# Making attention masks on ScalarE and VectorE instead of GpSimd, in a cross-attention and expert layer on one Trainium2 core

## The chip, the core and the metric

The kernel runs on one core of a Trainium2 chip. Its engines have an instruction queue each: TensorE (PE in the profile, and PEld for its weight loads), VectorE (DVE), ScalarE (ACT), GpSimd (POOL) and SyncE (SP), which only starts transfers. The metric is the time of one execution on the device in microseconds (us), as the median of some runs.

## The reference, cut to what matters

The layer is a cross attention with compressed queries and keys, followed by a mixture of experts. What concerns the change is the mask: a query with id `s` may look at the keys `s - 8` to `s`, all others get -1e30.

```python
x = x + xattn(layernorm(x), ctx_2048, itok, W_kvc, W_dq, ...)   # 8 batches of 512 tokens, 1024 wide
x = x + ffn(layernorm(x), ...)                                  # 32 experts, 8 for each token

# in xattn
kv_c = kv @ W_kvc                    # 1024 -> 256
q_c = q @ W_dq                       # 1024 -> 384
...
k_ids = jnp.arange(lk)[None, None, :]                 # 0 .. 511
qs = seg_id[:, :, None]
good = (k_ids <= qs) & (k_ids >= qs - LOOKBACK)       # LOOKBACK = 8
scores = jnp.where(good[:, None, :, :], scores, NEG)  # NEG = -1e30
attn = jax.nn.softmax(scores, axis=-1)
```

## The kernel before, in words

The program has four stages one behind the other, each a block in which every engine has its own program: `compress`, `attend`, `project_and_route` and `run_experts`. The engines of a block meet only in semaphores, and the next block begins when all five programs have ended. All f32 products are done in three passes: each operand is split into a high part (rounded, made by ScalarE) and a low part (the difference, made by VectorE in `low_part`, L67), and `split_product` issues high x high, high x low and low x high (L60 to L62).

`compress` works through 8 batches of 512 tokens, with one loop trip for a batch. The weights are loaded and split first (`split`, L258 and L361). For a batch, x is loaded (L171, four transfers on SyncE's queue), VectorE takes its moments (L372 to L380: the last of them adds epsilon to the variances, a 128x4 operation), ScalarE takes the square root (L252), and VectorE normalises x in place with four instructions of 128x1024 (`normalise`, L387). TensorE then turns x, 128 columns at a time (L313); ScalarE copies each turned piece from PSUM to SBUF as its high part (`evacuate`, L256), and VectorE makes the low part (L392). The context is loaded as a whole (L186, L195; its buffer first holds W_kvc, so the first load waits for that split) and turned the same way, without moments. Three products give the compressed queries, two the compressed keys, and a small one with W_kr the rotary keys; each is evacuated by ScalarE (L276) and VectorE (L408), and SyncE stores them in DRAM (L208).

The order on each queue is written out by hand, and a batch's trip prepares the next: VectorE's trip (L405) does product 0, four context pieces, product 1, four more, then moments and normalise of the next x, products 2 and 3, five pieces of the next x, product 4, the last three pieces and the rotary keys. TensorE has the same order: the transposes of the next x stand between the products 3 and 4 and wait for its normalisation (L308).

The masks of all batches are made by GpSimd in the same stage (L215 to L244), in a loop that waits for no other engine except at its start, where ids and keys must be in. For each batch it makes five passes over 128 x 4 x 512 values: key minus id, that clipped to -8 to 0, the difference of the two, its square, and min(square, 1) times -1e30 in bf16. A wait follows each pass. The batch's mask then goes to DRAM (L238). Behind the loop GpSimd starts three transfers that blank parts of the output, of x1n and of the expert table (L239 to L242), and waits for all.

Of the kernel before, what the change touches and what calls it, by code (L numbers as in the profile page):

```python
# [11 lines left out]
ALU = mybir.AluOpType  # L12
ACT = mybir.ActivationFunctionType
AX_X = mybir.AxisListType.X
ds = bass.ds

P = 128
BANK = 512

B, L, D = 8, 512, 1024  # L20
# [83 lines left out]
def compress(nc, x, ctx_in, itok, W_dq, W_kvc, W_kr, ident_in, cos_in, sin_in, keys_in, pads_in, qcT, kvcT, krT, masks,  # L104
# [5 lines left out]
    with ExitStack() as ctx:  # L110
# [12 lines left out]
        stats, mv = mem.sb("stats", [P, LT, 2, 6]), mem.sb("mv", [P, LT, 2])  # L123
        var, sd, rstd = (mem.sb(n, [P, LT]) for n in ("var", "sd", "rstd"))
        ids_i, ids, keys = mem.sb("ids_i", [P, TT], I32), mem.sb("ids", [P, TT]), mem.sb("keys", [P, L])
        off, inside = mem.sb("off", [P, LT, L]), mem.sb("inside", [P, LT, L])
        mask, zeros = mem.sb("mask", [P, LT, L], BF16), mem.sb("zeros", [P, D])
        tp = mem.bank("tp", TPB)
        prod = mem.bank("prod", PB)
# [21 lines left out]
        stored = mem.sem("stored")  # L151
        qc_stored, qc_free = mem.sem("qc_stored"), mem.sem("qc_free")
        out_free = mem.sem("out_free")
        keys_in_ok, mask_at, mask_out, blanked = (mem.sem(n) for n in ("keys_in", "mask_at", "mask_out", "blanked"))
        block = ctx.enter_context(nc.Block())

        def tokens(src, start, n=LT):
# [55 lines left out]

        @block.gpsimd
        def _(pool):  # L215
            done = [0]

            def link(instruction):
                done[0] += 1
                instruction.then_inc(mask_at, 1)  # L220
                pool.wait_ge(mask_at, done[0])

            link(pool.memset(zeros[:], 0.0))
            pool.wait_ge(keys_in_ok, 32)
            link(pool.tensor_copy(ids[:], ids_i[:]))
            shape = [P, LT, L]
            for b in range(B):


                of_token = ids[:, b * LT:(b + 1) * LT].unsqueeze(2).broadcast_to(shape)  # L230
                link(pool.tensor_tensor(off[:], keys[:].unsqueeze(1).broadcast_to(shape), of_token, ALU.subtract))
                link(pool.tensor_scalar(inside[:], off[:], 0.0, float(-LOOKBACK), ALU.min, ALU.max))
                link(pool.tensor_tensor(off[:], inside[:], off[:], ALU.subtract))
                link(pool.tensor_tensor(inside[:], off[:], off[:], ALU.mult))
                if b:
                    pool.wait_ge(mask_out, b * 16)
                link(pool.tensor_scalar(mask[:], inside[:], 1.0, NEG, ALU.min, ALU.mult))
                pool.dma_start(masks[b], mask[:]).then_inc(mask_out, 16)  # L238
            pool.dma_start(out[T:T + P, :], zeros[:]).then_inc(blanked, 16)  # L239
            pool.dma_start(x1n[T:T + P, :], zeros[:]).then_inc(blanked, 16)  # L240
            pool.dma_start(table.rearrange("(n p) c -> n (p c)", p=P),
                           pads_in.broadcast_to([SLOTS // P + 1, 2 * P])).then_inc(blanked, 16)  # L242
            pool.wait_ge(mask_out, B * 16)
            pool.wait_ge(blanked, 48)  # L244

        @block.scalar
        def _(act):
            act.dma_start(ids_i[:], itok.rearrange("b (t p) -> p (b t)", p=P), allow_slow_non_contiguous=True).then_inc(keys_in_ok, 16)
            act.dma_start(keys[:], keys_in).then_inc(keys_in_ok, 16)
            def deviation(b):  # L250
                act.wait_ge(var_ok, b + 1)
                act.activation(sd[:], var[:], ACT.Sqrt).then_inc(sd_ok, 1)  # L252

            def evacuate(b, n):
                act.wait_ge(tp_ok, b * NT + n + 1)
                act.activation(xT[n // DC][0][:, n % DC, :], tp[n % TPB][:], ACT.Copy).then_inc(tp_hi, 1)  # L256

            def split(k):  # L258
                (hi, _), whole = pieces[k]
                act.wait_ge(w_in[k], 32 if k == 3 else 16)  # L260
                act.activation(hi, whole, ACT.Copy).then_inc(w_hi, 1)

            split(0)
            split(1)
            deviation(0)
            split(2)
            split(3)
            for n in range(DC):
                evacuate(0, n)

            def trip(b, ahead):
                def product(m, dst):
                    act.wait_ge(prod_ok, b * NM + m + 1)
                    if m in (0, QCC):
                        act.wait_ge(qc_free if m == 0 else out_free, b + 1)
                    act.activation(dst, prod[m % PB][:], ACT.Copy).then_inc(prod_hi, 1)  # L276

                product(0, qc[0][:, 0, :])
                for n in range(CTX_FIRST):
                    evacuate(b, DC + n)  # L280
                product(1, qc[0][:, 1, :])
                for n in range(CTX_FIRST, DC):
                    evacuate(b, DC + n)
                if ahead:
                    deviation(b + 1)
                product(2, qc[0][:, 2, :])
                product(QCC, kvc[0][:, 0, :])
                if ahead:
                    for n in range(X_FIRST):
                        evacuate(b + 1, n)  # L290
                product(QCC + 1, kvc[0][:, 1, :])
                if ahead:
                    for n in range(X_FIRST, DC):
                        evacuate(b + 1, n)
                act.wait_ge(prod_ok, b * NM + NM)
                rope_swap(act, swapped, prod[(NM - 1) % PB]).then_inc(swap_ok, 1)
                act.wait_ge(turned_ok, b + 1)
                act.activation(kr[0][:], turned[:], ACT.Copy).then_inc(prod_hi, 1)

            trips(act, trip)  # L300
# [56 lines left out]
        def _(dve):  # L357
# [45 lines left out]
            dve.wait_ge(consts_in, 32)  # L403

            def trip(b, ahead):  # L405
                def product(m, lo, hi):
                    dve.wait_ge(prod_hi, b * NM + m + 1)
                    low_part(dve, lo, prod[m % PB][:], hi).then_inc(prod_done, 1)  # L408

                def compressed(m):  # L410
                    product(m, qc[1][:, m, :], qc[0][:, m, :])

                def compressed_ctx(m):
                    product(QCC + m, kvc[1][:, m, :], kvc[0][:, m, :])

                compressed(0)
                for n in range(CTX_FIRST):
                    evacuate(b, DC + n)
                compressed(1)
                for n in range(CTX_FIRST, DC):  # L420
                    evacuate(b, DC + n)
                if ahead:
                    moments(b + 1)
                    normalise(b + 1)
                compressed(2)
                compressed_ctx(0)
                if ahead:
                    for n in range(X_FIRST):
                        evacuate(b + 1, n)
                compressed_ctx(1)  # L430
                if ahead:
                    for n in range(X_FIRST, DC):
                        evacuate(b + 1, n)

                dve.wait_ge(swap_ok, b + 1)
                dve.tensor_tensor(turned[:], prod[(NM - 1) % PB][:], cos[:], ALU.mult).then_inc(turn_ok, 1)
                dve.tensor_tensor(swapped[:], swapped[:], sin[:], ALU.mult).then_inc(turn_ok, 1)
                dve.wait_ge(turn_ok, b * 2 + 2)
                dve.tensor_tensor(turned[:], turned[:], swapped[:], ALU.add).then_inc(turned_ok, 1)
                dve.wait_ge(prod_hi, b * NM + NM)  # L440
                low_part(dve, kr[1][:], turned[:], kr[0][:]).then_inc(prod_done, 1)
# [492 lines left out]
def project_and_route(nc, x, wo_copy, W_gate, ident_in, before_in, numbers_in, outT, out, x1n, table, tile_table):  # L934
    PIECE = 2
    with ExitStack() as ctx:
# [27 lines left out]
        logit_ps, count_ps = misc[0][:, 0:E], misc[1][:, 0:2 * E]  # L964

        names = ("consts_in", "wo_hi", "wo_lo", "split_hi", "split_lo", "acc_ok", "x1_ok",
                 "stat_ok", "mv_ok", "var_ok", "sd_ok", "rstd_ok", "xn_ok", "xn_out", "tp_ok", "tp_out", "logit_ok",
                 "logit_out", "top_ok", "top_at_ok", "top_f_ok", "chosen_ok", "member_ok", "ntop_ok", "w8_ok", "winv_ok",
                 "entry_w", "entry_n", "count_ok", "rank_ok", "picked_ok", "place_ok", "slot_f_ok", "slot_ok", "scattered",
                 "count_out", "chain", "dve_at", "pool_at", "table_ok", "x1_out", "tile_out")  # L970
# [205 lines left out]
        def _(dve):  # L1176
# [15 lines left out]
            def norm(t, i):  # L1192
                buf = x1[i % 2]
                dve.wait_ge(sem["x1_ok"], t * 2 + 2)
                for n in range(2):
                    o = dve.bn_stats(stats[:, n, :], buf[:, n * BANK:(n + 1) * BANK])
                o.then_inc(sem["stat_ok"], 1)
                dve.wait_ge(sem["stat_ok"], t + 1)
                dve.sem_inc(sem["dve_at"], 1)
                dve.bn_aggr(mv[:], stats[:].rearrange("p a s -> p (a s)")).then_inc(sem["mv_ok"], 1)  # L1200
                dve.wait_ge(sem["mv_ok"], t + 1)
                dve.tensor_scalar(var[:], mv[:, 1:2], EPS, None, ALU.add).then_inc(sem["var_ok"], 1)
                dve.wait_ge(sem["sd_ok"], t + 1)
                dve.reciprocal(rstd[:], sd[:]).then_inc(sem["rstd_ok"], 1)
                dve.wait_ge(sem["rstd_ok"], t + 1)
                if not is_first(t):
                    dve.wait_ge(sem["xn_out"], t * 16)
                    dve.wait_ge(sem["tp_ok"], t * 2)
# [510 lines left out]
```

## Time and profile before

| | |
|---|---|
| median of 3 runs | 7086.44 us (7081.53 to 7095.41) |
| profiled execution, span | 7087.6 us (no other time of it is listed) |
| PE busy | 6791.9 us (96%) |
| DVE busy | 3785.7 us (53%) |
| ACT busy | 2574.5 us (36%) |
| POOL busy | 2802.3 us (40%) |
| `compress` in the trace | 0 to 412.2 us |

The span runs from the first to the last instruction. Busy shares are averages over four stages with different limits, so a stage has to be looked at by itself: the stretch tables give the busy time of each engine between two times, the granted TensorE clock (1.00 is full speed) and the DMA engines' share. A timeline row gives start, duration, engine and line, what is written and read, and in brackets the idle time in front of it with what ended it.

### The profile page before, as it was taken

What the parts mean: (1) busy time and instruction counts of PE and PEld (TensorE: products, weight loads), DVE (VectorE), ACT (ScalarE), POOL (GpSimd) and SP (SyncE); (2) the same over time, 40 slices, a digit from 0 to 9 for tenths busy, and PEclk for the clock granted to TensorE, in tenths of its full rate; (3) what the DMA queues carried; (4) which work ended last, traced back from release to release, by engine and by line L of the source; (5) the groups of instructions that cost most, each with busy time, mean ns of one, the idle gap of its engine ahead of it and who ended that gap; (6) DMA issues with size and microseconds to landing.
All of it is one profiled execution on the core that took longest, in us unless ns stands there. A gap on an engine that the chain in (4) does not pass through costs nothing.

```text
span 7087.6 us, 126293 instructions
## 1 busy us (share of the span) xinstructions
PE 6791.9 (96%) x33628; PEld 5780.4 (82%) x33629; DVE 3785.7 (53%) x6626; ACT 2574.5 (36%) x4490; POOL 2802.3 (40%) x2655
## 2 busy tenths in 40 slices
PE   4989999999999989999699999999999999999999
PEld 4867777777777768888699999999999999999998
DVE  7657777777777763444444344444344343444442
ACT  2345555555555552222223233232233232332221
POOL 8122223232222312333444445444545454554443
PEclk8999999999999999999899999999999999999999
DMA  3652322323223233333345555455455454555453
GB/s 136 216 188 88 115 94 104 115 82 115 99 100 115 81 122 107 109 111 104 113 110 128 111 131 136 105 125 115 109 131 131 109 131 109 131 135 131 108 119 72
DMA packets 563462, 831.25 MB, mean 117 GB/s; under 512 B 218304, under 2 KB 364353, under 8 KB 563266
## 3 DMA queue, kind: packets, MB, share of 16 engines
q1 hardware_dynamic: 292450, 537.33, 21.9%
q0 software_dynamic: 110016, 292.17, 19.4%
q10 hardware_dynamic: 160928, 0.91, 1.3%
q8 instruction: 35, 0.57, 0.0%
q14 instruction: 33, 0.27, 0.0%
HBM read 589.49 MB, written 250.09 MB: 118 GB/s over the span
## 4 chain that ended last, share of the span: by engine, by line
PE 43%; DMA 2%; DVE 2%; issue 2%; ACTq 1%; ACT 1%; DVEq 0%; SPq 0%; POOL 0%; POOLq 0%
PE d_gate L60 5%; PE d_gate L62 5%; PE d_gate L61 5%; PE d_up L61 4%; PE d_up L62 4%; PE d_up L60 4%; PE d_yps L60 4%; PE d_yps L62 4%; PE d_yps L61 4%; DMA d_raw<-in_L_ffn_down_proj 2%; PE d_hturn L1546 1%; DVE d_w_lo L67 1%; ACT d_w_hi L1461 1%; ACTq L1370 1%; DVE d_xT_lo L67 1%
## 5 line engine op out<-in xcount | busy, mean ns | idle before, releaser
L1421 POOL DMA_INDIRECT d_x<-x1n,d_rows x1088 | 1121.6, 1031 | 357.2 <-issue 318.1
L1431 POOL DMA_INDIRECT out_rows<-d_y,d_slots x272 | 469.2, 1725 | 1487.1 <-issue 850.0
L60 PE MATMUL d_gate<-d_w_hi,d_xT_hi 128*128 x2176 | 764.3, 351 | 66.7 <-DVE d_xT_lo L67 64.8
L62 PE MATMUL d_gate<-d_w_hi,d_xT_lo 128*128 x2176 | 740.3, 340 | 0.0
L61 PE MATMUL d_gate<-d_w_lo,d_xT_hi 128*128 x2176 | 740.1, 340 | 0.0
L62 PE MATMUL d_up<-d_w_hi,d_xT_lo 128*128 x2176 | 736.8, 339 | 0.0
L60 PE MATMUL d_up<-d_w_hi,d_xT_hi 128*128 x2176 | 736.8, 339 | 0.0
L61 PE MATMUL d_up<-d_w_lo,d_xT_hi 128*128 x2176 | 736.8, 339 | 0.0
L1477 ACT ACTIVATE d_xT_hi<-d_turned 128x512 fp32r<-128x512 f32 x544 | 313.8, 625 | 938.4 <-PE d_up L62 511.5
L60 PE MATMUL d_yps<-d_w_hi,d_hT_hi 128*128 x1632 | 648.1, 397 | 1.3 <-DVE d_hT_lo L67 1.3
L62 PE MATMUL d_yps<-d_w_hi,d_hT_lo 128*128 x1632 | 642.3, 394 | 0.0
L61 PE MATMUL d_yps<-d_w_lo,d_hT_hi 128*128 x1632 | 641.6, 393 | 0.0
L1642 DVE TENSOR_TENSOR d_inner<-d_silu,d_up 128x384 f32<-128x384 f32 x272 | 150.4, 553 | 907.8 <-PE d_up L62 588.9
L1601 DVE STREAM_TRANSPOSE d_turned<-d_x 128x1024 f32<-128x1024 f32 x272 | 338.8, 1246 | 458.9 <-issue 329.6
L757 ACT ACTIVATE b_probs<-b_probs,b_nmax 128x512 f32<-128x512 f32 x512 | 371.1, 725 | 484.2 <-DVE b_nmax L826 478.2
L603 POOL CAST b_uq_hi<-b_uq_raw 128x384 fp32r<-128x384 f32 x128 | 64.8, 506 | 1084.1 <-PE b_proj L62 1084.1
L1504 ACT ACTIVATE d_silu<-d_gate 128x384 f32<-128x384 f32 x272 | 133.6, 491 | 931.6 <-PE d_gate L62 927.9
L60 PEld LDWEIGHTS d_gate<-d_w_hi,d_xT_hi 128*128 128x128 f32 x2176 | 411.5, 189 | 74.1 <-issue 73.9
L1058 POOL DMA_INDIRECT table<-c_entry,c_slot x256 | 247.8, 968 | 551.3 <-DVE c_slot L1255 475.6
L1615 DVE TENSOR_SCALAR d_y<-d_yps,d_slots 128x512 f32<-128x512 f32 x272 | 203.9, 750 | 480.7 <-PE d_yps L62 480.5
L826 DVE CUSTOM_DVE_ANT_0 b_probs<-b_scores,b_mask 128x512 f32<-128x512 f32 x512 | 351.1, 686 | 155.2 <-PE b_scores L673 148.4
L60 PE MATMUL c_acc<-c_wo_hi,c_oT_hi 128*128 128x512 f32 x1024 | 405.8, 396 | 20.5 <-DVE c_wo_lo L67 20.2
(241 smaller groups left out, 16268.1 us busy)
## 6 DMA issues: line engine op xcount, KB each, us to landing
d_raw<-in_L_ffn_gate_proj SPq DMA_DIRECT2D x62, 768.0 KB, 5.1
d_raw<-in_L_ffn_up_proj SPq DMA_DIRECT2D x62, 768.0 KB, 5.0
d_raw<-in_L_ffn_down_proj SPq DMA_DIRECT2D x62, 768.0 KB, 6.5
outT<-b_out SPq DMA_DIRECT2D x129, 256.0 KB, 2.0
c_raw<-outT SPq DMA_DIRECT2D x128, 256.0 KB, 5.0
b_uq_raw<-in_L_xattn_W_uq SPq DMA_DIRECT2D x32, 768.0 KB, 4.5
b_qc_hi<-qcT_hi SPq DMA_DIRECT2D x32, 768.0 KB, 4.3
b_qc_lo<-qcT_lo SPq DMA_DIRECT2D x32, 768.0 KB, 5.7
```

Source lines behind the costliest of these rows:

```text
L60: pe.matmul(out, lhsT_hi, rhs_hi, start=start, stop=False)
L61: pe.matmul(out, lhsT_hi, rhs_lo, start=False, stop=False)
L62: return pe.matmul(out, lhsT_lo, rhs_hi, start=False, stop=stop)
L757: act.activation(probs[i][:, t, :], probs[i][:, t, :], ACT.Exp, bias=nmax[:, i, t:t + 1], scale=-1.0, accum_out=rsum[:, i, t:t + 1]).then_ ...
L826: dve.tensor_tensor_reduce(probs[i][:, t, :], s_ps[t % SB][:], mask[odd][:, t, :], -SCALE, 3e38, ALU.add, ALU.min, nmax[:, i, t:t + 1]).th ...
L1058: pool.indirect_dma_start(table, bass.IndirectOffsetOnAxis(slot[i % 2][:, k:k + 1].bitcast(U32), 0), entry[i % 2][:, k, :], None).then_inc ...
L1421: pool.indirect_dma_start(xg[i % 2][:, n, :], None, x1n.rearrange("t (a d) -> (t a) d", a=QUARTERS), bass.IndirectOffsetOnAxis(rows[i][:, ...
L1431: pool.indirect_dma_start(out, bass.IndirectOffsetOnAxis(slots[i][:, 0:1].bitcast(U32), 0), y[i % 2][:], None, compute_op=ALU.add).then_in ...
L1477: act.activation(xT[0][:, half, :], turned[:, half, :], ACT.Copy).then_inc(x_hi, 1)
L1601: dve.transpose(turned[:].rearrange("p c (n q) -> p c n q", q=BLOCK), xg[i % 2][:].rearrange("p n (c j) -> p c n j", j=BLOCK)).then_inc(x_ ...
L1615: dve.tensor_scalar(y[i % 2][:, BANK:D], y_ps[1][:], slots[i][:, 1:2].bitcast(F32), None, ALU.mult).then_inc(y1_out, 1)
L1642: dve.tensor_tensor(inner[:], silu[:], u_ps[:, 0:M], ALU.mult).then_inc(inner_ok, 1)
```

## The change

ScalarE makes `|key - id + 4|` for each of the four 128-token pieces of a batch, as an activation `Abs` with the bias `4 - id`, behind its first four context evacuations (`distances`). VectorE makes the mask from it in one pass, `(distance > 4.5) * -1e30` in bf16 (`penalties`), behind its context pieces and in front of the moments of the next x. GpSimd keeps the making of `4 - id`, the blank transfers, which now come first, and the mask transfers, one for each batch when VectorE has made it. In `project_and_route` three semaphores of VectorE become one counter.

```diff
-        off, inside = mem.sb("off", [P, LT, L]), mem.sb("inside", [P, LT, L])
+        away = mem.sb("away", [P, LT, L])
...
         @block.gpsimd
         def _(pool):
-            done = [0]
-
-            def link(instruction):
-                done[0] += 1
-                instruction.then_inc(mask_at, 1)
-                pool.wait_ge(mask_at, done[0])
-
-            link(pool.memset(zeros[:], 0.0))
+            pool.memset(zeros[:], 0.0).then_inc(ids_ok, 1)
             pool.wait_ge(keys_in_ok, 32)
-            link(pool.tensor_copy(ids[:], ids_i[:]))
-            shape = [P, LT, L]
-            for b in range(B):
-
-
-                of_token = ids[:, b * LT:(b + 1) * LT].unsqueeze(2).broadcast_to(shape)
-                link(pool.tensor_tensor(off[:], keys[:].unsqueeze(1).broadcast_to(shape), of_token, ALU.subtract))
-                link(pool.tensor_scalar(inside[:], off[:], 0.0, float(-LOOKBACK), ALU.min, ALU.max))
-                link(pool.tensor_tensor(off[:], inside[:], off[:], ALU.subtract))
-                link(pool.tensor_tensor(inside[:], off[:], off[:], ALU.mult))
-                if b:
-                    pool.wait_ge(mask_out, b * 16)
-                link(pool.tensor_scalar(mask[:], inside[:], 1.0, NEG, ALU.min, ALU.mult))
-                pool.dma_start(masks[b], mask[:]).then_inc(mask_out, 16)
+            pool.tensor_scalar(ids[:], ids_i[:], -1.0, LOOKBACK / 2, ALU.mult, ALU.add).then_inc(ids_ok, 1)
+            pool.wait_ge(ids_ok, 2)
             pool.dma_start(out[T:T + P, :], zeros[:]).then_inc(blanked, 16)
             pool.dma_start(x1n[T:T + P, :], zeros[:]).then_inc(blanked, 16)
             pool.dma_start(table.rearrange("(n p) c -> n (p c)", p=P),
                            pads_in.broadcast_to([SLOTS // P + 1, 2 * P])).then_inc(blanked, 16)
+            for b in range(B):
+                pool.wait_ge(mask_ok, b + 1)
+                pool.dma_start(masks[b], mask[:]).then_inc(mask_out, 16)
             pool.wait_ge(mask_out, B * 16)
             pool.wait_ge(blanked, 48)
...
         # ScalarE
+            def distances(b):
+
+                if not isinstance(b, int) or b:
+                    act.wait_ge(mask_ok, b)
+                for t in range(LT):
+                    i = act.activation(away[:, t, :], keys[:], ACT.Abs, bias=ids[:, ds(b * LT + t, 1)])
+                i.then_inc(away_ok, 1)
...
             for n in range(DC):
                 evacuate(0, n)
+            act.wait_ge(ids_ok, 2)
...
                 product(0, qc[0][:, 0, :])
                 for n in range(CTX_FIRST):
                     evacuate(b, DC + n)
+                distances(b)
                 product(1, qc[0][:, 1, :])
...
         # VectorE
+                def penalties():
+
+                    dve.wait_ge(away_ok, b + 1)
+                    if not isinstance(b, int) or b:
+                        dve.wait_ge(mask_out, b * 16)
+                    dve.tensor_scalar(mask[:], away[:], LOOKBACK / 2 + 0.5, NEG, ALU.is_gt, ALU.mult).then_inc(mask_ok, 1)
...
                 for n in range(CTX_FIRST, DC):
                     evacuate(b, DC + n)
+                penalties()
                 if ahead:
                     moments(b + 1)
                     normalise(b + 1)
...
         # project_and_route, VectorE
-                o.then_inc(sem["stat_ok"], 1)
-                dve.wait_ge(sem["stat_ok"], t + 1)
+                o.then_inc(sem["norm_at"], 1)
+                dve.wait_ge(sem["norm_at"], t * 3 + 1)
...
-                dve.reciprocal(rstd[:], sd[:]).then_inc(sem["rstd_ok"], 1)
-                dve.wait_ge(sem["rstd_ok"], t + 1)
+                dve.reciprocal(rstd[:], sd[:]).then_inc(sem["norm_at"], 1)
+                dve.wait_ge(sem["norm_at"], t * 3 + 3)
```

## Rows read from the trace of the kernel before

**Rows 1.** The head of the profile page: the span.
```profile
span 7087.6 us, 126293 instructions
```

**Rows 2.** Stretches between first products: length, busy per engine (instructions), clock, DMA share, GB/s.
```profile
0.00:62.64 62.64, 7.32 (x32) 6.57 (x34) 44.89 (x32) 12.53 (x16) 41.66 (x18) 0.94 0.43 135
62.64:119.08 56.44, 39.69 (x191) 33.25 (x191) 38.02 (x40) 11.46 (x23) 54.67 (x16) 0.82 0.35 136
119.08:179.48 60.40, 39.92 (x190) 32.83 (x191) 50.03 (x44) 14.87 (x28) 58.82 (x16) 0.83 0.38 139
179.48:220.46 40.98, 38.41 (x191) 31.66 (x191) 32.08 (x44) 14.48 (x28) 26.59 (x11) 0.96 0.75 202
220.46:257.66 37.20, 36.68 (x191) 30.30 (x191) 24.20 (x44) 14.12 (x28) 0.00 (x0) 1.00 0.70 257
...
369.16:412.20 43.04, 32.70 (x158) 26.87 (x158) 13.59 (x21) 12.73 (x23) 0.00 (x0) 0.94 0.25 100
```

**Rows 3.** Waits, 0 to 420 us: us in total, times, the longest.
```profile
PE a_tp L313 <- DVE a_x_raw L387: 82.2, 3, 48.4
```

**Rows 4.** VectorE in order of time: start and duration in us first.
```profile
16.72 1.76 DVE L67 TENSOR_TENSOR a_wdq_lo<-a_qc_hi,a_wdq_hi 128x1536 fp32r<-128x1536 f32 x1 [16.58 <-ACT a_wdq_hi L261]
...
25.40 1.50 DVE L380 TENSOR_SCALAR a_var<-a_mv 128x4 f32<-128x4 f32 x1
...
27.39 20.90 DVE L387 TENSOR_SCALAR a_x_raw<-a_x_raw,a_mv,a_rstd 128x1024 f32<-128x1024 f32 x4
...
52.11 4.71 DVE L67 TENSOR_TENSOR a_wkr_lo<-a_swapped,a_wkr_hi 128x256 fp32r<-128x256 f32 x1
...
279.62 0.17 DVE L380 TENSOR_SCALAR a_var<-a_mv 128x4 f32<-128x4 f32 x1
...
280.28 2.98 DVE L387 TENSOR_SCALAR a_x_raw<-a_x_raw,a_mv,a_rstd 128x1024 f32<-128x1024 f32 x4
```

**Rows 5.** GpSimd in order of time.
```profile
21.00 0.21 POOL L225 CAST a_ids<-a_ids_i 128x32 f32<-128x32 int32 x1 [19.14 <-DMA a_keys<-in_keys]
...
26.96 4.51 POOL L233 TENSOR_TENSOR a_off<-a_inside,a_off 128x2048 f32<-128x2048 f32 x1
```

**Rows 6.** TensorE in order of time.
```profile
57.48 3.68 PE L313 MATMUL a_tp<-a_ident,a_x_raw 128*128 128x128 f32 x16 [5.44 <-DVE a_xT_lo L67]
...
134.78 2.45 PE L313 MATMUL a_tp<-a_ident,a_ctx_raw 128*128 128x128 f32 x16 [2.78 <-DVE a_ctxT_lo L67]
...
194.36 3.18 PE L313 MATMUL a_tp<-a_ident,a_ctx_raw 128*128 128x128 f32 x16 [1.97 <-DVE a_ctxT_lo L67]
...
282.65 0.39 PE L61 MATMUL a_prod<-a_ctxT_lo,a_wkvc_hi 128*128 128x512 f32 x1
282.88 0.39 PE L62 MATMUL a_prod<-a_ctxT_hi,a_wkvc_lo 128*128 128x512 f32 x1
283.40 2.72 PE L313 MATMUL a_tp<-a_ident,a_x_raw 128*128 128x128 f32 x20
```

**Rows 7.** ScalarE in order of time, batch 4.
```profile
264.00 2.06 ACT L256 ACTIVATE a_ctxT_hi<-a_tp 128x512 fp32r<-128x512 f32 x4
270.66 0.60 ACT L276 ACTIVATE a_qc_hi<-a_prod 128x512 fp32r<-128x512 f32 x1 [4.60 <-PE a_prod L62]
```

**Rows 8.** A stretch of batch 2; columns as in rows 2.
```profile
196.00:198.00 2.00, 2.00 (x10) 1.90 (x9) 2.00 (x5) 1.49 (x3) 1.91 (x2) 0.50 0.00 0
```

**Rows 9.** Transfers issued from 0 to 420 us: count, KB each, median us to landing.
```profile
a_x_raw<-in_x SPq DMA_DIRECT2D x32, 512.0 KB, 6.7
a_ctx_raw<-in_ctx SPq DMA_DIRECT2D x8, 2048.0 KB, 7.6
...
table<-in_pad_entries POOLq DMA_DIRECT2D x1, 1025.0 KB, 19.8
```

**Rows 10.** The same, from 200 to 230 us.
```profile
a_x_raw<-in_x SPq DMA_DIRECT2D x4, 512.0 KB, 14.4
```

**Rows 11.** A stretch of the start; columns as in rows 2.
```profile
20.00:40.00 20.00, 0.00 (x0) 0.00 (x0) 19.61 (x19) 2.31 (x3) 18.57 (x6) 1.00 0.01 4
```

More of the change, by code:

```diff
@@ L153, in compress @@
         out_free = mem.sem("out_free")
-        keys_in_ok, mask_at, mask_out, blanked = (mem.sem(n) for n in ("keys_in", "mask_at", "mask_out", "blanked"))
+        keys_in_ok, ids_ok, mask_out, blanked = (mem.sem(n) for n in ("keys_in", "ids_ok", "mask_out", "blanked"))
+        away_ok, mask_ok = mem.sem("away_ok"), mem.sem("mask_ok")
         block = ctx.enter_context(nc.Block())
@@ L966, in project_and_route @@
         names = ("consts_in", "wo_hi", "wo_lo", "split_hi", "split_lo", "acc_ok", "x1_ok",
-                 "stat_ok", "mv_ok", "var_ok", "sd_ok", "rstd_ok", "xn_ok", "xn_out", "tp_ok", "tp_out", "logit_ok",
+                 "norm_at", "var_ok", "sd_ok", "xn_ok", "xn_out", "tp_ok", "tp_out", "logit_ok",
                  "logit_out", "top_ok", "top_at_ok", "top_f_ok", "chosen_ok", "member_ok", "ntop_ok", "w8_ok", "winv_ok",
@@ L1196, in norm @@
                     o = dve.bn_stats(stats[:, n, :], buf[:, n * BANK:(n + 1) * BANK])
-                o.then_inc(sem["stat_ok"], 1)
-                dve.wait_ge(sem["stat_ok"], t + 1)
+                o.then_inc(sem["norm_at"], 1)
+                dve.wait_ge(sem["norm_at"], t * 3 + 1)
                 dve.sem_inc(sem["dve_at"], 1)
-                dve.bn_aggr(mv[:], stats[:].rearrange("p a s -> p (a s)")).then_inc(sem["mv_ok"], 1)
-                dve.wait_ge(sem["mv_ok"], t + 1)
+                dve.bn_aggr(mv[:], stats[:].rearrange("p a s -> p (a s)")).then_inc(sem["norm_at"], 1)
+                dve.wait_ge(sem["norm_at"], t * 3 + 2)
                 dve.tensor_scalar(var[:], mv[:, 1:2], EPS, None, ALU.add).then_inc(sem["var_ok"], 1)
                 dve.wait_ge(sem["sd_ok"], t + 1)
-                dve.reciprocal(rstd[:], sd[:]).then_inc(sem["rstd_ok"], 1)
-                dve.wait_ge(sem["rstd_ok"], t + 1)
+                dve.reciprocal(rstd[:], sd[:]).then_inc(sem["norm_at"], 1)
+                dve.wait_ge(sem["norm_at"], t * 3 + 3)
                 if not is_first(t):
```

## The prediction

> **What bounds the kernel now.** The page gives a span of 7087.6 us [rows 1]; it shows no other time for the profiled execution, and the median of the three runs, 7086.44 us, lies 1.2 us below it, less than the 14 us between those runs. So I work in the span and move the difference to the median. I first cut the trace at the starts of the first product of each batch [rows 2]: the mask work belongs to the first stage, which ends at 412.2 us, and the rest (7087.6 - 412.2 = 6675 us) is not touched, except that three semaphores of one engine become one counter there, with as many waits as before: 0 us. In the first stage the reader is to see two regimes. While GpSimd is busy (batches 0 to 2) a batch takes 56.44, 60.40 and 40.98 us, and TensorE is busy for about 40 us of it; with GpSimd at 0.00 a batch takes 37.20 us and TensorE is busy for 36.68. Batches 3 to 6 together take 369.16 - 220.46 = 148.70 us, four times that.
>
> What ends last in the slow batches is in the waits: TensorE waits 82.2 us in three pieces for VectorE's normalised x (L387) [rows 3]. Then VectorE in order of time [rows 4]: the four normalise instructions of batch 0 take 20.90 us, those of batch 5 take 2.98. The 128x4 addition ahead of them takes 1.50 against 0.17, and the subtraction for W_kr on only 256 columns takes 4.71 where 1536 columns took 1.76 before GpSimd's passes began. GpSimd's passes lie back to back over these instructions, one of 4.51 us over the start of normalise [rows 5]. I read it so: a VectorE instruction that reads and writes SBUF waits out a whole GpSimd pass; those that read PSUM don't.
>
> **Start to the first product of batch 0, now 62.64 us.** The addition shrinks from 1.50 to 0.17, so normalise begins at 27.39 - 1.33 = 26.06 and ends at 29.04 with 2.98. VectorE then splits W_kvc, 2048 columns, at the rate of the undisturbed 1536 in 1.76: 2.35, to 31.4, and W_kr in 0.4, to 31.8. TensorE's 32 transposes start at 29.2; at the low clock 16 take 3.68 [rows 6], so they end at about 36.5; from their end to the product it was 62.64 - (57.48 + 3.68) = 1.48. The first product starts at 38.0: **24.6 us gained**. The bounds are 37 (the clock is up earlier) and 40.
>
> **Batches 0 to 6.** Each falls to the 37.20 us of an undisturbed batch plus what the change adds. ScalarE gets four activations of 128x512 behind its first four context evacuations. Four of that size take 2.06 us there, and the idle time behind them, ahead of the next product, is 4.60 us [rows 7]: nothing, and even at 1 us each they would fit. VectorE gets one pass, 128x2048 f32 to bf16, in front of moments and normalise. No such shape is in the trace. Normalise is the same operation on f32: 0.745 us for 1024 columns (2.98 / 4), of which 0.17 is fixed (the 128x4 addition), so 0.17 + 2 x 0.575 = 1.32; the lower end is 1.1. The upper end is the subtraction's one element at a time, 1.76 x 2048 / 1536 = 2.35. I take 1.3, by the nearer operation. The Trainium skill, "VectorE: DVE Perf Modes", section "The perf-mode tier table", gives 1227 ns for 2048 f32 elements in such an operation, and 2293 ns without its doubling; seven batches would then pay 8.6 us, or 16.1.
>
> Is the pass on the path? In an undisturbed batch the last product ahead of the transposes of the next x starts its last matmul at 282.88 and the next would follow 0.23 later (as this one did behind the one before), but the transposes start at 283.40 [rows 6], behind normalise's end at 280.28 + 2.98 = 283.26 [rows 4]. TensorE already waits 0.3 us, so nothing covers the pass: it is paid in full, in the seven batches that prepare another. In batch 7 nothing waits. VectorE has idle time ahead of product 1, but the pass stands behind it in the queue. The pass's own waits (ScalarE's distances, the transfer of the previous mask) are satisfied some 5 and 30 us earlier.
>
> So: 56.44 + 60.40 + 40.98 + 148.70 = 306.5 us become 7 x (37.2 + 1.3) = 269.5: **37.0 us gained**, the pass's 9.1 already paid. With the start, 61.6.
>
> **Two debits.** First the clock. Each batch now has a TensorE stall of 0.3 + 1.3 = 1.6 us. After a stall of 1.97 us in batch 2 the granted clock fell to 0.50 [rows 6, 8] and the 16 transposes took 3.18; the batch lost 40.98 - 37.20 = 3.78, so 1.8 beyond the stall. Another stall, of 2.78 us in batch 1, was followed by transposes of 2.45 us, much less of a loss. So one stall of two, both longer than 1.6 us; I take one in four for the shorter ones, 1.8 x 7 / 4 = 3 us; the bounds are 0 and 12.6.
>
> Second, the blanking. GpSimd's three blank transfers move from behind the passes to about 21.3 us, when the keys are in and the ids converted [rows 5]; the mask transfers then follow in the same queue, one per batch, and nothing but the same mask buffer waits for them. The table's transfer took 19.8 us to land, and x loads issued under it took 14.4 instead of 6.7 [rows 9, 10]. It will be issued some 1.5 us later, behind the other two, at about 22.7, and land at up to 42.5. Under it falls the context load that SyncE issues when W_kvc is split, at 31.4; alone it takes 7.6, with the 7.7 that x lost 15.3, so 46.7. TensorE wants it at 38.0 + 5.5 (24 matmuls at 0.23) = 43.5: **3 us lost**; the bounds are 0 and 5. The next x load, issued at 36.5, is wanted at about 56 and has the room.
>
> Sum: 61.6 - 3 - 3 = 55.6. Span 7032.0; from the median 7086.44 - 55.6 = 7030.8, say 7031.
>
> **Rivals.**
> *The pass runs at one element at a time.* 7 x (2.35 - 1.3) = 7.4 us more: 7038. For it: the output is bf16, which no row shows. Against: the sources and the operation are those of normalise. 12%.
>
> *The clock falls at every stall.* 7 x 1.8 = 12.6 instead of 3, or the context load holds longer: 7040. For it: the stall is as regular as the loop. Against: of the two stalls seen, the longer one cost little. 14%.
>
> *VectorE is slowed by transfers, not by GpSimd.* Then nothing is gained, and the pass costs 9.1: 7096, which is +0.13%. Against: in 20 to 40 us the DMA share is 0.01 [rows 11], and normalise of batch 0 takes 20.90 there. 4%.
>
> *Slower: the clock never recovers within a batch.* A batch's TensorE work, 36.68 us, would at half clock take up to 36.7 us more; seven batches lose 257 against 61.6 gained: 7282. It decides from 61.6 / 7 = 8.8 us of low-clock loss a batch. For it: a stall now recurs in every batch. Against: after the fall in batch 2 the whole batch lost only 1.8 to it, and the batches with stalls of 16 us still had a mean clock of 0.82. 3%. The Trainium skill, "TensorE: Matmul & The Clock Gate", Part 1, says that the gate follows how busy the array has lately been; by that rule a stall may cost the clock, but an array busy for the other 37 us of a batch gets it back.
>
> **How the numbers follow.** The forecast has 67%; its own range, from the bounds of the start (-1 to +2), the pass (1.1 to 1.5), the clock (0 to 7) and the load (0 to 5), is 7023 to 7038. The first two rivals end at 7038 and 7040, or 7047 together. With the run-to-run scatter the 8-in-10 range is 7016 to 7046. A measurement of this kernel can tell about 0.2% (14 us) from no change; all but the last two rivals pass that, so faster 0.93; the transfer rival is within it, with a little for mixtures: 0.04; slower 0.03.
>
> **What the new profile would show.** Right: the four normalise instructions of every batch near 3 us; GpSimd nearly idle in the first stage; the first product at 38 us; batches of 38.5 us with a wait of TensorE for normalise of about 1.6 us in each; the stage's end near 357. The pass's own row decides 1.3 against 2.35; the granted clock behind each of these stalls decides the second rival; the landing of the first context load and a wait of TensorE for it in batch 0 decide the 3 us. I am wrong if normalise stays long without GpSimd, if ScalarE's activations make its next product late, or if the time after the first stage moves.

## The result, and the profile after

The changed kernel takes 7032.04 us (median of 4 runs, 7025.78 to 7045.5) against 7090.92 us for the kernel before (4 runs, 7081.53 to 7096.92): a ratio of 0.9922, 95% interval 0.9908 to 0.9936. The span of its profiled execution is 7033.0 us against 7087.6. The forecast was 7031 us for the median and 7032.0 for the span. The total agrees to 1 us, but not because each step did: two of its terms missed by 3 and 5 us in opposite directions.

The changed kernel's trace, cut at the first products as in [rows 2] (length, busy time of PE, PEld, DVE, ACT and POOL with instructions, clock, DMA share, GB/s):

```profile
0.00:36.71 36.71, 5.72 (x33) 5.40 (x34) 19.41 (x32) 12.21 (x16) 3.54 (x10) 1.00 0.90 207
36.71:83.22 46.51, 39.73 (x190) 32.77 (x191) 22.94 (x41) 14.12 (x27) 0.56 (x1) 0.93 0.54 194
83.22:121.59 38.37, 36.72 (x190) 30.30 (x191) 25.23 (x45) 16.55 (x32) 0.53 (x1) 1.00 0.56 205
...
275.01:313.21 38.20, 36.66 (x190) 30.31 (x191) 25.24 (x45) 16.62 (x32) 0.53 (x1) 1.00 0.56 208
313.21:356.34 43.13, 32.68 (x158) 26.87 (x158) 14.72 (x22) 15.18 (x27) 0.53 (x1) 0.93 0.28 112
356.34:7033.00 6676.66, 6486.59 (x32108) 5526.27 (x32108) 3509.68 (x6269) 2452.58 (x4267) 2621.19 (x2597) 0.99 0.42 114
```

The stage ends at 356.3 us instead of 412.2; that is 55.9 us. The rest of the kernel is 1.3 us longer than the 6675.40 us it took before, which makes the 54.6 us of the span; no run shows a cause for the 1.3, and the nine other profiles of this case scatter by more in that part (from the first product of the second stage on they take 6654 to 6667 us). So the change is that of the first stage, and it divides by the starts of the first products:

| stretch | before | after | gained |
|---|---|---|---|
| start to the first product | 62.64 | 36.71 | 25.9 |
| batch 0 | 56.44 | 46.51 | 9.9 |
| batch 1 | 60.40 | 38.37 | 22.0 |
| batch 2 | 40.98 | 38.36 | 2.6 |
| batches 3 to 6 | 148.70 | 153.26 | -4.6 |

Batches 0 to 2 gain, batches 3 to 6, where GpSimd had already been done before the change, lose 1.15 us each, and batch 0 stands 8 us above its neighbours.

VectorE after, in order of time: start, duration, what ran, as in [rows 4].

```profile
26.05 2.98 DVE L382 TENSOR_SCALAR a_x_raw<-a_x_raw,a_mv,a_rstd 128x1024 f32<-128x1024 f32 x4
28.94 2.28 DVE L67 TENSOR_TENSOR a_wkvc_lo<-a_ctx_raw,a_wkvc_hi 128x2048 fp32r<-128x2048 f32 x1
31.14 0.42 DVE L67 TENSOR_TENSOR a_wkr_lo<-a_swapped,a_wkr_hi 128x256 fp32r<-128x256 f32 x1
...
61.50 1.22 DVE L406 TENSOR_SCALAR a_mask<-a_away 128x2048 bf16<-128x2048 f32 x1
62.63 4.84 DVE L367 BATCH_NORM_STATS2 a_stats<-a_x_raw 128x6 f32<-128x512 f32 x8
```

Normalise of batch 0 takes 2.98 us instead of 20.90, the split of W_kr 0.42 instead of 4.71, and the new pass 1.22, straight in front of the moments. TensorE after, in order of time, with the wait in brackets:

```profile
29.13 5.72 PE L308 MATMUL a_tp<-a_ident,a_x_raw 128*128 128x128 f32 x32 [29.13 <-DVE a_x_raw L382]
...
47.55 3.67 PE L308 MATMUL a_tp<-a_ident,a_ctx_raw 128*128 128x128 f32 x16 [5.11 <-DMA a_ctx_raw<-in_ctx]
...
110.10 2.72 PE L308 MATMUL a_tp<-a_ident,a_x_raw 128*128 128x128 f32 x20 [1.23 <-DVE a_x_raw L382]
```

Two waits are to be seen: 1.23 us for normalise, which recurs in every batch, and 5.11 us in batch 0, for the first context load. The transfers issued from 0 to 62 us tell why that load is late (count, KB each, median us to landing; the context row holds two loads, the late one and the next):

```profile
a_ctx_raw<-in_ctx SPq DMA_DIRECT2D x2, 2048.0 KB, 12.4
table<-in_pad_entries POOLq DMA_DIRECT2D x1, 1025.0 KB, 19.5
```

The table's transfer was issued at 22.8 us and landed at 42.3; the context load, issued at 31.3, got through behind it. Two stretches, one under the table's transfer and one behind it, show the DMA engines as busy in both, but moving little in the first (the last two columns are DMA share and GB/s):

```profile
29.00:31.00 2.00, 1.87 (x9) 1.91 (x10) 2.00 (x2) 0.60 (x1) 0.00 (x0) 1.00 1.06 76
43.00:45.00 2.00, 0.00 (x0) 0.00 (x0) 0.69 (x1) 0.17 (x1) 0.00 (x0) 1.00 1.03 424
```

### The profile page after: what moved, and what is told of

It reads as the page before. It is cut to its first block, busy times and chain, and to the rows that moved or that the text cites. A ratio compares the mean times of both kernels' runs of the same rounds, so it can differ in the third digit from the quotient of the medians.

```text
span 7033.0 us, 126395 instructions
## 1 busy us (share of the span) xinstructions
PE 6784.8 (96%) x33628; PEld 5773.2 (82%) x33629; DVE 3718.2 (53%) x6634; ACT 2593.5 (37%) x4522; POOL 2629.0 (37%) x2615
## 4 chain that ended last, share of the span: by engine, by line
PE 43%; DMA 2%; DVE 2%; issue 1%; ACTq 1%; ACT 1%; DVEq 1%; SPq 0%; POOL 0%; POOLq 0%
PE d_gate L60 5%; PE d_gate L62 5%; PE d_gate L61 5%; PE d_up L61 5%; PE d_up L60 5%; PE d_up L62 5%; PE d_yps L60 5%; PE d_yps L62 4%; PE d_yps L61 4%; DMA d_raw<-in_L_ffn_down_proj 2%; PE d_hturn L1549 1%; ACT d_w_hi L1464 1%; DVE d_w_lo L67 1%; ACTq L1373 1%; DVE d_xT_lo L67 1%
## 5 line engine op out<-in xcount | busy, mean ns | idle before, releaser
L60 PE MATMUL d_gate<-d_w_hi,d_xT_hi 128*128 x2176 | 763.4, 351 | 69.1 <-DVE d_xT_lo L67 67.4
L60 PE MATMUL d_up<-d_w_hi,d_xT_hi 128*128 x2176 | 736.8, 339 | 0.0
L60 PE MATMUL d_yps<-d_w_hi,d_hT_hi 128*128 x1632 | 648.3, 397 | 1.3 <-DVE d_hT_lo L67 1.3
L60 PEld LDWEIGHTS d_gate<-d_w_hi,d_xT_hi 128*128 128x128 f32 x2176 | 410.7, 189 | 76.2 <-issue 76.0
L60 PE MATMUL c_acc<-c_wo_hi,c_oT_hi 128*128 128x512 f32 x1024 | 405.6, 396 | 20.6 <-DVE c_wo_lo L67 20.4
```

The costliest lines, as they stand in the source:

```text
L60: pe.matmul(out, lhsT_hi, rhs_hi, start=start, stop=False)
```

## The experiments

The first product of the second stage (L60, with W_qr) starts 14.7 us after the end of the first stage before the change and 14.5 after it. It is a mark that shows a change of the first stage without the scatter of the whole, 11 to 20 us between runs of one kernel.

| kernel | first product of the second stage | time, us |
|---|---|---|
| before | 426.87 | 7090.92 (4 runs) for the changed kernel; 7089.58 (9 runs) and 7086.42 (1) for the others |
| changed | 370.88 | 7032.04 (4 runs) |
| blanking later | 365.01 | 7029.21 (5) |
| pass early | 363.74 | 7025.68 (4) |
| both | 354.25 | 7019.38 (5) |
| GpSimd's passes back, first try | 466.61 | 7133.98 (1) |
| GpSimd's passes back, second try | 435.66 | 7091.73 (1) |
| pass twice | 389.18 | 7049.52 (1) |
| GpSimd memsets | 380.21 | 7042.47 (1) |
| table out of SBUF | 364.39 | 7022.23 (1) |

**Is it GpSimd's passes? Putting them back, first try.** The theory is that nothing but the passes on GpSimd made VectorE slow.

```diff
             # in front of the loop that stores the masks, on GpSimd
+            for b in range(B):
+                of_token = ids[:, b * LT:(b + 1) * LT].unsqueeze(2).broadcast_to(shape)
+                link(pool.tensor_tensor(off[:], keys[:].unsqueeze(1).broadcast_to(shape), of_token, ALU.add))
+                link(pool.tensor_scalar(off[:], off[:], 0.0, float(-LOOKBACK), ALU.min, ALU.max))
+                link(pool.tensor_tensor(off[:], off[:], off[:], ALU.subtract))
+                link(pool.tensor_tensor(off[:], off[:], off[:], ALU.mult))
+                link(pool.tensor_scalar(spare[:], off[:], 1.0, NEG, ALU.min, ALU.mult))
```

> The changed kernel with five GpSimd passes for each batch, of the shapes of before, on spare buffers that nobody reads; masks are still made by ScalarE and VectorE. Theory (a VectorE instruction between SBUF tensors waits out a whole GpSimd pass): normalise of the first batches takes 15 to 21 us again, the passes over some 180 us cost as before, and with the mask pass on VectorE as well the span is 7090 to 7105. Rival (the gain came from somewhere else, such as the transfers' new order): normalise stays at 3 us, and the span at 7033.

Measured: 7133.98 us, far above both. Normalise was long again (17.52 and 14.03 us), but my edit had added a wait of its own, as VectorE's row for the mask of batch 1 shows:

```profile
194.51 1.23 DVE L423 TENSOR_SCALAR a_mask<-a_away 128x2048 bf16<-128x2048 f32 x1 [56.90 <-DMA masks<-a_mask]
```

The store of mask 0 stood on GpSimd's queue behind all the passes, and the next mask pass waited 56.90 us for the buffer. The run says nothing on the size; it shows what a queue costs when a store that somebody needs is put behind work that nobody needs.

**The second try**, with the first two stores between the passes:

```diff
             for b in range(B):
+                if b in (3, 5):
+                    store(b // 2 - 1)
                 of_token = ids[:, b * LT:(b + 1) * LT].unsqueeze(2).broadcast_to(shape)
...
+            for b in range(2, B):
+                store(b)
```

> The five GpSimd passes for each batch again, on spare buffers that nobody reads, but with the stores of masks 0 and 1 placed between them (ahead of the passes of batch 3 and 5), so that no mask pass waits for a store queued behind passes. Theory (VectorE's instructions between SBUF tensors wait out GpSimd passes, and that alone is what the change removed): normalise of batches 0 to 2 takes 14 to 21 us, TensorE waits 16 to 30 us for each, no wait for a mask store is left, and the span is 7090 to 7105: that of before plus the pass. Rival (part of the gain came from the transfers' order): the span stays well under 7090.

VectorE in this kernel, in order of time:

```profile
27.80 17.52 DVE L404 TENSOR_SCALAR a_x_raw<-a_x_raw,a_mv,a_rstd 128x1024 f32<-128x1024 f32 x4
45.23 5.68 DVE L67 TENSOR_TENSOR a_wkvc_lo<-a_ctx_raw,a_wkvc_hi 128x2048 fp32r<-128x2048 f32 x1
50.83 2.10 DVE L67 TENSOR_TENSOR a_wkr_lo<-a_swapped,a_wkr_hi 128x256 fp32r<-128x256 f32 x1
...
88.83 14.96 DVE L404 TENSOR_SCALAR a_x_raw<-a_x_raw,a_mv,a_rstd 128x1024 f32<-128x1024 f32 x4
```

7091.73 us: the gain is gone. No mask pass waits for a store. The mark stands at 435.66, 8.8 us behind the kernel before. That this is about seven mask passes is chance: against the kernel before the start is 4.1 us shorter (58.50 us), batches 0 and 1 are 1.9 and 0.0 longer, batch 2 is 6.6 longer (47.62 us; its mask pass lies beside GpSimd's last pass and takes 5.81 us), and only batches 3 to 6, behind the last GpSimd pass, pay 1.1 each for the mask pass. Passes on buffers that nobody reads bring the whole loss back, so it was not the masks' data, their transfers or the order of the transfers that cost the time before, but GpSimd at work beside VectorE.

**What of GpSimd's work holds VectorE up?** This kernel has memsets in place of the passes: GpSimd writes SBUF, and reads nothing.

```diff
+            for n in range(38):
+                pool.memset(spare[:], 0.0).then_inc(passed, 1)
+                pool.wait_ge(passed, n + 1)
```

> The changed kernel with 38 GpSimd memsets of 128x2048 on a spare buffer, one behind the other, from the blank transfers to about 95 us: GpSimd writes SBUF and reads none. If any GpSimd work on SBUF holds up VectorE: normalise of batch 0 grows from 2.98 to 6 to 10 us, and the subtractions for W_kvc and W_kr grow from 2.28 and 0.42 by up to 1.8 each. If only GpSimd's reading holds up instructions with two SBUF inputs: normalise grows, the two subtractions stay. If bandwidth is shared: all grow by one ratio.

VectorE, then GpSimd over the same stretch:

```profile
26.12 8.66 DVE L387 TENSOR_SCALAR a_x_raw<-a_x_raw,a_mv,a_rstd 128x1024 f32<-128x1024 f32 x4
34.70 2.27 DVE L67 TENSOR_TENSOR a_wkvc_lo<-a_ctx_raw,a_wkvc_hi 128x2048 fp32r<-128x2048 f32 x1
36.90 0.41 DVE L67 TENSOR_TENSOR a_wkr_lo<-a_swapped,a_wkr_hi 128x256 fp32r<-128x256 f32 x1
```

```profile
23.68 12.84 POOL L228 MEMSET a_spare<- 128x2048 f32 x6
```

Normalise (one SBUF input, f32, 0.745 us for 1024 columns) grew from 2.98 to 8.66; the two subtractions (two SBUF inputs) stayed at 2.27 and 0.41, though memsets ran beside them. In the kernel before and in the second try, where GpSimd also reads, both kinds grew. So the second case is shown, and the ratios, 2.9 and 1.0, rule out that all share a bandwidth. That the two take turns, whole instructions at a time, is what the numbers fit: the six memsets took 12.84 us where the next twelve, from 38 to 61 us, took 22.35, so 1.86 each and 11.2 for six: GpSimd lost 1.7 us to the four normalise pieces, and they 5.7 to it. The Trainium skill, "SBUF — State Buffer", section "Who interferes with whom", states this rule: a VectorE instruction in a two-port mode and a GpSimd instruction exclude each other for the whole instruction, while a VectorE instruction with two SBUF inputs is in the way only of a GpSimd instruction that reads SBUF. This trace agrees on both halves (8.66 against 2.98; 2.27 against 2.28).

**The late context load.** The three blank transfers are moved behind the store of mask 0:

```diff
-            pool.dma_start(out[T:T + P, :], zeros[:]).then_inc(blanked, 16)
-            ...   # and the two others
             for b in range(B):
                 pool.wait_ge(mask_ok, b + 1)
                 pool.dma_start(masks[b], mask[:]).then_inc(mask_out, 16)
+                if b == 0:
+                    ...   # the three transfers
```

> The changed kernel with the three blank transfers moved from the start to behind the first mask transfer. Theory (the table's transfer holds back the first context load, and the stall drops the clock): TensorE's wait of 5.1 us for the context goes, batch 0 takes 38.4 us instead of 46.5, and the span falls by about 8 us to 7025. Rival (the context load is late because it is issued behind the split of W_kvc, whatever else is in flight): batch 0 stays near 46 us and the span near 7033.

The wait for the context is gone. Batch 0 fell from 46.51 to 39.94 us, and the mark by 5.9 us, not 8. The 1.6 us that batch 0 still stands above 38.37 lie in its beginning, as the clock column of these stretches shows:

```profile
37.12:39.12 2.00, 2.00 (x5) 1.60 (x6) 0.00 (x0) 0.00 (x0) 0.00 (x0) 0.55 1.02 420
39.12:41.12 2.00, 2.00 (x7) 1.53 (x7) 0.00 (x0) 0.00 (x0) 0.00 (x0) 0.59 1.04 416
41.12:43.12 2.00, 2.00 (x10) 1.67 (x9) 0.00 (x0) 0.00 (x0) 0.00 (x0) 1.00 1.00 403
```

In this run the clock stood at about half, 1.2 GHz, for the first four microseconds of the product; in the changed kernel's it is 1.00 from 37 to 41 us. The work in front is the same in both (32 transposes behind the first normalise, then a pause of 1.87 and 1.86 us), and the kernel with both edits below, which has this edit too, shows 1.00 there, so this is a difference between executions, not one of the edit. In the mark there are also a start 0.4 us later and a batch 1 that is 0.3 us longer. The times, 7029.21 against 7032.04, can't be told apart by their intervals (ratios 0.9904 to 0.9931 and 0.9908 to 0.9936); the trace shows the effect.

**Why does 1 MB take 19.5 us?** Out and x1n, 0.5 MB each, land in 3.1 and 4.3 us. All 1025 rows of the table's transfer are read from the same 1 KB of DRAM. In this kernel that row is first brought to all partitions of SBUF, and the table is written from there, at the same place in the queue:

```diff
-            pool.dma_start(table.rearrange("(n p) c -> n (p c)", p=P),
-                           pads_in.broadcast_to([SLOTS // P + 1, 2 * P])).then_inc(blanked, 16)
+            pool.dma_start(table[0:SLOTS, :].rearrange("(q r p) c -> q r (p c)", q=P, p=P),
+                           pads[:].unsqueeze(1).broadcast_to([P, SLOTS // P // P, 2 * P])).then_inc(blanked, 16)
+            pool.dma_start(table[SLOTS:SLOTS + P, :].rearrange("(n p) c -> n (p c)", p=P), pads[0:1, :]).then_inc(blanked, 16)
```

> The changed kernel with the table blanked out of SBUF: the row of pads is first loaded to all partitions, and the table is written from there (as many bytes and rows, at the same place in the queue). Theory (the transfer is slow because all its 1025 reads go to the same 1 KB of DRAM): it lands in 4 to 8 us instead of 19.5, the first context load is not held back, batch 0 takes 38.4 to 40 us, the span falls by 6 to 8 us. Rival (the size or number of rows makes it slow): 15 us and more again, batch 0 at 46 us.

Its transfers from 0 to 100 us, and TensorE's first transposes of the next x:

```profile
table<-a_pads POOLq DMA_DIRECT2D x1, 1024.0 KB, 6.5
```

```profile
65.25 2.72 PE L312 MATMUL a_tp<-a_ident,a_x_raw 128*128 128x128 f32 x20 [1.26 <-DVE a_x_raw L386]
```

6.5 us instead of 19.5, for as many bytes and rows. No wait for the context is left, and batch 0 takes 38.4 us (its first product at 38.37, the next batch's at 76.73). The mark falls by 6.5 us and not by 8.1, as the first product starts 1.7 us later. The source made the transfer slow, and the transfer made the context late: both shown.

The edit changes two things, the memory that is read (SBUF instead of DRAM) and the one place (128 partitions instead of one row). That a source in DRAM is enough to make a transfer slow is ruled out by a copy from DRAM to DRAM in the second stage of the changed kernel, in which every byte of W_o (2048 x 1024 f32, 8 MB) is read once:

```profile
wo_copy<-in_L_xattn_W_o SPq DMA_DIRECT2D x1, 39.9
```

Eight times the bytes of the table took twice its time. What is left is the one place, though no run reads 1025 different rows of 1 KB from DRAM.

**Is the pass on the path?** It is moved to where VectorE idles, ahead of product 1:

```diff
                 for n in range(CTX_FIRST):
                     evacuate(b, DC + n)
+                penalties()
                 compressed(1)
                 for n in range(CTX_FIRST, DC):
                     evacuate(b, DC + n)
-                penalties()
```

> The changed kernel with VectorE's mask pass moved ahead of its product 1, where it idles for some 4 us. Theory (the pass lies on the path through normalise, 1.17 us in each of seven batches): batches 1 to 6 take 37.2 us instead of 38.4, TensorE's wait for normalise falls from 1.26 to under 0.2 us, the span falls by 7 x 1.17 = 8 us to 7025. Rival (the batch grew for another reason, such as ScalarE's four activations or the mask transfers): batches stay at 38.4 us, the span at 7033.

VectorE in batch 1 of this kernel:

```profile
93.90 1.23 DVE L406 TENSOR_SCALAR a_mask<-a_away 128x2048 bf16<-128x2048 f32 x1 [1.31 <-ACT a_away L248]
96.64 0.69 DVE L67 TENSOR_TENSOR a_qc_lo<-a_prod,a_qc_hi 128x512 fp32r<-128x512 f32 x1 [1.51 <-ACT a_qc_hi L270]
```

The pass waits 1.31 us for ScalarE's distances, and 1.51 us are still idle behind it. Batches 1 to 6 take 37.2 us ((306.08 - 83.03) / 6, between first products), no wait of a matmul for normalise is left in them, and the mark falls by 7.1 us. Of these, 6.9 are in batches 1 to 6; batch 0 gains 0.6 (45.91 us), as its context is late in this kernel too (TensorE waits 4.0 us for it), and the start is 0.4 later. The rival is out: ScalarE's four activations and the mask transfers are as in the changed kernel, and cost nothing in these batches.

**Both edits together:**

> Both edits together: blank transfers behind the first mask transfer, and the pass ahead of product 1. If the two costs are independent: batches of 37.2 us from batch 0 on, the span 16 us below the changed kernel, 7017. If one hides behind the other (the late context load gives the pass its cover in batch 0): some 1 us less than the sum.

```profile
36.46:73.63 37.17, 36.65 (x191) 30.31 (x191) 22.74 (x41) 13.67 (x27) 2.68 (x4) 1.00 0.77 187
73.63:110.81 37.18, 36.66 (x190) 30.30 (x191) 25.42 (x45) 16.55 (x32) 0.56 (x1) 1.00 0.71 280
```

Batch 0 takes 37.17 us and the others 37.2: the floor of the undisturbed batch before [rows 2], with the masks made in the same stage. The mark falls by 16.6 us; the late context (8.1) and seven passes of 1.17 come to 16.3, and the start is 0.25 shorter, so neither cost hides behind the other. The falls of the two single edits, 5.9 and 7.1, add up to 3.6 less. Most of that lies in the start and in batch 0 of those two runs: in both the first product begins 0.4 us later than in the changed kernel, with the clock at about half for four microseconds, and with the pass alone moved TensorE still waits for the context. 7019.38 us is the lowest time of all, 0.9910 of before (0.9896 to 0.9923); against the changed kernel that is 12.7 us in the medians, with intervals that overlap; the trace shows the effect.

**Does the stall let the clock fall?** The pass is done twice, which doubles the stall:

```diff
                     dve.tensor_scalar(mask[:], away[:], LOOKBACK / 2 + 0.5, NEG, ALU.is_gt, ALU.mult).then_inc(twice, 1)
+                    dve.wait_ge(twice, b + 1)
+                    dve.tensor_scalar(mask[:], away[:], LOOKBACK / 2 + 0.5, NEG, ALU.is_gt, ALU.mult).then_inc(mask_ok, 1)
```

> The changed kernel with the mask pass done twice, one behind the other. Theory (only the pass's own time is on the path, and the clock holds): TensorE's wait for normalise grows from 1.26 to about 2.5 us, batches 1 to 6 from 38.4 to 39.6 us, the granted clock stays 1.00, the stage ends 8.5 us later. Rival (a stall of this length lets the clock fall, as the one of 1.97 us did before the change): batches of 41 us and more, with a clock of 0.5 behind the stalls and the transposes at 3.2 to 4.5 us instead of 2.7.

TensorE in batch 1 of this kernel, and a stretch behind its stall (clock in the third column from the end):

```profile
114.14 3.59 PE L309 MATMUL a_tp<-a_ident,a_x_raw 128*128 128x128 f32 x20 [2.52 <-DVE a_x_raw L383]
```

```profile
116.14:118.14 2.00, 2.00 (x10) 1.90 (x9) 1.84 (x4) 1.49 (x3) 0.00 (x0) 0.50 1.03 418
```

For comparison the changed kernel, at the same place, behind its stall of 1.23:

```profile
112.10:114.10 2.00, 1.94 (x11) 1.68 (x12) 2.00 (x5) 1.35 (x3) 0.00 (x0) 1.00 1.03 418
```

The rival is right at this length: behind each of the seven stalls of 2.44 to 2.53 us the clock fell to 0.50, the transposes took up to 3.6 us instead of 2.72, and a batch takes 40.9 us (114.14 to 155.07), 2.6 more than 38.4. Of these, 1.25 are the second pass; the other 1.3 I put down to the clock. At the changed kernel's 1.15 to 1.26 us the clock stayed at 1.00 behind all seven. So the forecast's second rival was one pass away.

The length of a stall does not settle it alone. Behind the stall of 2.78 us in batch 1 of the kernel before [rows 6] the clock stayed at 1.00:

```profile
134.00:136.00 2.00, 1.22 (x9) 0.86 (x9) 2.00 (x5) 0.53 (x1) 1.70 (x2) 1.00 0.70 262
```

And behind the pause of 1.81 to 1.96 us between the first transposes of a run and its first product, the clock fell in three of seven kernels (blanking later, pass early, memsets) and stayed at 1.00 in four (changed, both edits, pass twice, table out of SBUF).

## Why the prediction was right, and where not

- **The bound and the cause** held: VectorE's instructions between SBUF tensors waited for GpSimd's passes; the passes put back bring the loss back. The rule read from it, that a VectorE instruction which reads and writes SBUF waits out a whole GpSimd pass, was too wide. With memsets normalise and the mask pass (2.68 instead of 1.22) were held up, and the two-input subtractions were not. And already in the kernel before, the moments (L372, one SBUF input) took 4.84 us beside two of GpSimd's passes, as they do after the change with GpSimd idle (the row at 62.63 above). One of the two passes is the lower row:

```profile
80.63 4.84 DVE L372 BATCH_NORM_STATS2 a_stats<-a_x_raw 128x6 f32<-128x512 f32 x8
82.49 7.08 POOL L237 TENSOR_SCALAR a_mask<-a_inside 128x2048 bf16<-128x2048 f32 x1
```

- **The start** gained 25.9 us, forecast 24.6. Normalise ran from 26.05 to 29.03 and the splits ended at 31.56, as worked out; the transposes were faster, 32 in 5.72 us instead of twice 3.68. That the clock came up while they ran is likely, but not shown: they went at 7 in a microsecond from 30 to 33 us and at 10 in the next, yet the clock column stands at 1.00 all the while.
- **The pass** costs 1.22 us on VectorE and 1.15 us on the path (38.37 - 37.20 = 1.17 in batch 1), forecast 1.3; seven of them are 8.1 us instead of 9.1. That its output is bf16 took nothing from its rate: the first rival is out.
- **ScalarE's activations** took 2.55 us and left 3.57 us idle in front of its next product in batch 0, about 2.1 in later ones: nothing, as forecast.
- **The clock debit** was 3 us for stalls of the pass, and was 0: the stall was 1.2 us, not the 1.6 I had worked out, and no fall followed. Of the 0.3 us that I took as waiting in front of the transposes [rows 6], the last matmul itself filled all but 0.13 (282.88 + 0.39 = 283.27 against 283.40).
- **The blanking debit** was 3 us, bounded at 5, and was 8.1 (46.51 - 38.37). The mechanism and the landing were right: 46.7 was forecast, TensorE went on at 47.55. But the step's bound was wrong in two ways. TensorE was ready at 42.4, not 43.5, as the start had gained more; and behind the 5.11 us the clock was at half (0.50 from 47 to 53 us), so 16 transposes took 3.67 us instead of 1.91 and the next six matmuls ran at half rate. The clock had its own term in the sum, for the stalls of the pass alone; this stall was not in it.

The sum: 1.3 us better at the start, 1 in the passes, 3 in the clock, 5.1 worse in the blanking. That 55.6 came out as 55.9 in the stage (54.6 in the span) is these cancelling, and to that extent luck. The range of 7023 to 7038 was also drawn too tight for its parts: its four bounds added up give 7022 to 7040, and they take the clock up to 7 us where its own debit had 12.6.

Of the other rivals, the transfers did not slow VectorE (normalise of batch 0 takes 2.98 us with a DMA share of 0.93 from 26 to 29 us), and the slow side did not come: the clock came back within every batch, even with the pass done twice.

## What to carry to other kernels

A pass on GpSimd is not free because GpSimd is idle: look at the durations of VectorE's instructions between SBUF tensors beside it, and against the same rows in a stretch where GpSimd rests. When work is taken off a queue, what stood behind it moves forward: look up what those transfers will run into, and price the stall with the clock behind it. And a new pass costs nothing or all of its length according to where it stands in its queue: here 7 us from one line to another.

## What the runs showed of the hardware

- A 1 MB transfer whose 1025 rows are all read from one 1 KB of DRAM took 19.5 us, and other transfers hardly moved under it (76 GB/s in all at a DMA share of 1.06, against 424 behind it); from SBUF the same rows took 6.5 us.
- GpSimd memsets hold up VectorE's f32 operation with one SBUF input (2.98 to 8.66 us) and leave subtractions of two SBUF inputs alone (2.28 and 2.27 us); passes that also read hold up both (17.52 and 5.68 us). The moments, with one SBUF input, took 4.84 us beside such passes and without them.
- Behind stalls of 1.15 to 1.26 us in an otherwise busy TensorE the clock stayed at 2.4 GHz in seven cases of seven; behind stalls of 2.44 to 2.53 us it fell to 1.2 GHz in seven of seven. The length alone does not decide: of seven pauses of 1.81 to 1.96 us ahead of a first product, three were followed by a fall, and in the kernel before a stall of 1.97 us was [rows 6, 8] and one of 2.78 us was not.
